# Load order and prelude order in a fused gated-attention and ternary-FFN kernel

### What does this kernel compute?

```python
# attention, x is (4, 1024, 256); H = 4 heads, HK = 64, HV = 128
q = (x @ Wq) * HK ** -0.5; k = x @ Wk; v = x @ Wv
g = log_sigmoid(x @ gk_w1 @ gk_w2 + gk_b) / 16.0      # low rank 16
S = exp(g_t)[:, None] * S + k_t[:, None] * v_t[None, :]; o_t = q_t @ S   # scan over t, per head
o = o * rsqrt(mean(o * o, -1) + eps) * rms_w
attn = (o * silu(x @ Wg)) @ Wo
x = layernorm(x + attn)
# FFN, hidden 1024, weights w* with per-row scales s*
h = silu((x @ w1.T) * s1) * ((x @ w2.T) * s2)
h = gelu((h @ h1.T) * s_h1); h = gelu((h @ h2.T) * s_h2)
x = layernorm(x + (h @ w3.T) * s3)
```

### Which lines change?

The x tile is loaded first. The low-rank gate weights, `gk_b` and `rms_w` are issued on ScalarE's queue instead of SyncE's. The rest of the attention weights comes as two transfers (v columns, gate columns), each split when it has landed. The copy of w1, w2, w3 into `dw` is issued only when w_o and rms_w have landed. In VectorE's program `wo_lo` moves behind the first gate and the first scaled q. The waits of TensorE and ScalarE are divided accordingly.

```diff
--- before.py
+++ after.py
@@ -212,7 +212,9 @@
         consts_in = sem("consts_in")
         gates_in = sem("gates_in")
         wqk_in = sem("wqk_in")
-        wrest_in = sem("wrest_in")
+        wv_in = sem("wv_in")
+        wg_in = sem("wg_in")
+        wo_in = sem("wo_in")
         w123_copied = sem("w123_copied")
         wh_copied = sem("wh_copied")
         w123_in = sem("w123_in")
@@ -331,19 +333,16 @@
 
         @block.sync
         def _(sp):
-            sp.dma_start(raw_gk1, gk1).then_inc(gates_in, 16)
-            for i in range(4):
-                sp.dma_start(gk2_raw[rank_rows(i), :], gk2).then_inc(gates_in, 16)
-            sp.dma_start(gkb_sb[:], gk_b).then_inc(gates_in, 16)
             sp.dma_start(xs[:], xT[0]).then_inc(x_in, 16)
             sp.dma_start(raw_attn[:, :, 0:2 * D], w_attn[:, :, 0:2 * D]).then_inc(wqk_in, 16)
-            sp.dma_start(raw_attn[:, :, 2 * D:], w_attn[:, :, 2 * D:]).then_inc(wrest_in, 16)
-            sp.dma_start(raw_o, w_o).then_inc(wrest_in, 16)
+            sp.dma_start(raw_attn[:, :, 2 * D:4 * D], w_attn[:, :, 2 * D:4 * D]).then_inc(wv_in, 16)
+            sp.dma_start(raw_attn[:, :, 4 * D:], w_attn[:, :, 4 * D:]).then_inc(wg_in, 16)
+            sp.dma_start(raw_o, w_o).then_inc(wo_in, 16)
             sp.dma_start(cst[:], consts).then_inc(consts_in, 16)
             sp.dma_start(masks[:], level_mask).then_inc(consts_in, 16)
-            sp.dma_start(rms[:], rms_w.rearrange("(p o) -> p o", o=1)).then_inc(consts_in, 16)
             sp.dma_start(w3s[:], w3_s.partition_broadcast(P)).then_inc(consts_in, 16)
             sp.dma_start(scales[:], s_in).then_inc(consts_in, 16)
+            sp.wait_ge(wo_in, 32)
             sp.dma_start(dw[:, 0:N123], w123).then_inc(w123_copied, 16)
             sp.wait_ge(w123_copied, 16)
 
@@ -570,7 +569,7 @@
                 nxt = lambda j: feature_group(g_next(t, j), j, t + 1)
                 if first:
                     pe.wait_ge(w_split, 2)
-                    pe.wait_ge(consts_in, 5 * 16)
+                    pe.wait_ge(consts_in, 4 * 16)
                 token_group(t, 0)
                 level(t, 0, first)
                 diag(t, first)
@@ -578,6 +577,8 @@
                 token_group(t, 2)
                 level(t, 1, first)
                 token_group(t, 3)
+                if first:
+                    pe.wait_ge(w_split, 3)
                 token_group(t, 4)
                 level(t, 2, first)
                 token_group(t, 5)
@@ -643,6 +644,7 @@
             for j in range(3, 7):
                 feature_group(j, j, 0)
             tile(0, first=True)
+            pe.wait_ge(w_split, 4)
             with pe.Fori(1, NT - 1) as t:
                 tile(t)
             tile(NT - 1, last=True)
@@ -810,10 +812,14 @@
                 nc.scalar.activation(ogt_hi[:].rearrange("p h c -> p (h c)"), ps[:, bank_x, :],
                                      ACT.Copy).then_inc(ogt_hi_out, 1)
 
-            def v_out(t, b):
+            def v_out(t, b, first=False):
+                if first and b == 2:
+                    act.wait_ge(w_split, 3)
                 evacuate(g_vg(t, b), 7 + b, v[:, b, :], ACT.Copy)
 
-            def gate_out(t, b):
+            def gate_out(t, b, first=False):
+                if first and b == 2:
+                    act.wait_ge(w_split, 4)
                 evacuate(g_vg(t, 4 + b), 11 + b, gate[:, b, :], ACT.Silu)
 
             def square(t, i):
@@ -865,7 +871,7 @@
                 v_out(t, 1)
                 if not first:
                     normed_heads(t - 1, 1)
-                v_out(t, 2)
+                v_out(t, 2, first)
                 if not first:
                     normed_heads(t - 1, 2)
                 v_out(t, 3)
@@ -874,7 +880,7 @@
                 gate_out(t, 0)
                 gate_out(t, 1)
                 round_piece(t, 2)
-                gate_out(t, 2)
+                gate_out(t, 2, first)
                 if not first:
                     hi_o(t - 1, 0)
                 gate_out(t, 3)
@@ -913,6 +919,11 @@
                 nxt(6)
                 square(t, 1)
 
+            act.dma_start(raw_gk1, gk1).then_inc(gates_in, 16)
+            for i in range(4):
+                act.dma_start(gk2_raw[rank_rows(i), :], gk2).then_inc(gates_in, 16)
+            act.dma_start(gkb_sb[:], gk_b).then_inc(gates_in, 16)
+            act.dma_start(rms[:], rms_w.rearrange("(p o) -> p o", o=1)).then_inc(wo_in, 16)
             act.preload_act_table_set("natural_log_exp_and_others")
             act.wait_ge(gates_in, 6 * 16)
             for j in range(3):
@@ -1255,20 +1266,26 @@
             nc.vector.tensor_tensor(wa_lo[:, :, 0:2 * D], raw_attn[:, :, 0:2 * D],
                                     wa_hi[:, :, 0:2 * D].bitcast(F32), ALU.subtract).then_inc(w_split, 1)
             low_rank(0)
-            dve.wait_ge(wrest_in, 32)
-            nc.vector.tensor_copy(wa_hi[:, :, 2 * D:], raw_attn[:, :, 2 * D:]).then_inc(w_hi, 1)
-            dve.wait_ge(consts_in, 5 * 16)
+
+            def split_part(arrived, cols, n):
+                dve.wait_ge(arrived, 16)
+                nc.vector.tensor_copy(wa_hi[:, :, cols], raw_attn[:, :, cols]).then_inc(w_hi, 1)
+                dve.wait_ge(w_hi, n)
+                nc.vector.tensor_tensor(wa_lo[:, :, cols], raw_attn[:, :, cols], wa_hi[:, :, cols].bitcast(F32),
+                                        ALU.subtract).then_inc(w_split, 1)
+
+            split_part(wv_in, slice(2 * D, 4 * D), 2)
+            split_part(wg_in, slice(4 * D, 6 * D), 3)
+            dve.wait_ge(wo_in, 32)
             nc.vector.tensor_scalar(wo_hi[:], raw_o, rms[:], None, ALU.mult).then_inc(w_hi, 1)
-            dve.wait_ge(w_hi, 3)
-            nc.vector.tensor_tensor(wa_lo[:, :, 2 * D:], raw_attn[:, :, 2 * D:],
-                                    wa_hi[:, :, 2 * D:].bitcast(F32), ALU.subtract)
-            nc.vector.scalar_tensor_tensor(wo_lo[:], raw_o, rms[:], wo_hi[:].bitcast(F32), ALU.mult,
-                                           ALU.subtract).then_inc(w_split, 1)
             neg_gate(0)
             dve.wait_ge(zeroed, 3)
             start_q(0, 0, 5)
             start_q(0, 1, 5)
-            dve.wait_ge(consts_in, 5 * 16)
+            dve.wait_ge(w_hi, 4)
+            nc.vector.scalar_tensor_tensor(wo_lo[:], raw_o, rms[:], wo_hi[:].bitcast(F32), ALU.mult,
+                                           ALU.subtract).then_inc(w_split, 1)
+            dve.wait_ge(consts_in, 4 * 16)
             tile(0, first=True)
             with dve.Fori(1, NT - 1) as t:
                 tile(t)
@@ -1363,7 +1380,7 @@
             nc.gpsimd.memset(gk1_b[:].bitcast(F32), 0.0).then_inc(zeroed, 1)
             nc.gpsimd.memset(att[:], 0.0).then_inc(zeroed, 1)
             nc.gpsimd.memset(state[:, 0, :, :], 0.0).then_inc(zeroed, 1)
-            pool.wait_ge(consts_in, 5 * 16)
+            pool.wait_ge(consts_in, 4 * 16)
 
             def totals(t, l):
```

### Where does the old version spend its time?

The page is one execution under the profiler, slowest core; times in us unless marked ns, Lnnn a source line. Parts: engine busy times, 40 slices in busy tenths (PEclk is TensorE's granted clock), DMA queues, the critical chain, the costliest instruction groups (busy, mean ns, idle before and its releaser), DMA issues.

```text
span 1092.0 us, 23612 instructions
## 1 busy us (share of the span) xinstructions
PE 1027.3 (94%) x9464; PEld 850.1 (78%) x9464; DVE 623.8 (57%) x1187; ACT 439.9 (40%) x722; POOL 34.2 (3%) x66
## 2 busy tenths in 40 slices
PE   6798999998889887999999999999999999999997
PEld 4676777777777676888888888888888888888886
DVE  5666778687878777534634624624625625535534
ACT  3446665655656643412512512512522522422421
POOL 2010101000010100000000000000000000000000
PEclk9899999999999998999999999999999999999999
DMA  7591211110110127000000000000000000000000
GB/s 253 219 317 30 66 46 58 46 59 32 59 65 26 47 64 292 1 1 1 20 0 1 19 0 0 19 0 0 19 0 0 19 0 0 19 0 1 20 1 21
DMA packets 16951, 50.28 MB, mean 46 GB/s; under 512 B 1744, under 2 KB 10384, under 8 KB 16144
## 3 DMA queue, kind: packets, MB, share of 16 engines
q1 hardware_dynamic: 16912, 49.72, 13.2%
HBM read 45.52 MB, written 15.73 MB: 56 GB/s over the span
## 4 chain that ended last, share of the span: by engine, by line
PE 79%; DVE 13%; DMA 3%; issue 2%; ACT 1%; SPq 1%; DVEq 0%; ACTq 0%
PE ps L659 53%; PE ps L406 11%; PE ps L737 5%; PE ps L461 5%; DMA stage<-dw 2%; PE ps L522 2%; DVE og L1125 1%; DVE state L1138 1%; DVE k L1029 1%; DVE att L1043 1%; DVE x L1094 1%; PE ps L557 1%; DVE ex L1118 1%; DVE x_lo L998 1%; DMA scales<-in_s_in 1%
## 5 line engine op out<-in xcount | busy, mean ns | idle before, releaser
L940 ACT ACTIVATE hf<-ps,scales 128x512 f32<-128x512 f32 x128 | 88.0, 688 | 342.3 <-PE ps L659 342.2
L659 PE MATMUL ps<-ha_hi,wh1r 128*128 128x512 f32 x512 | 200.0, 391 | 0.0
L659 PE MATMUL ps<-ha_lo,wh1r 128*128 128x512 f32 x512 | 199.3, 389 | 0.0
L659 PE MATMUL ps<-hb_lo,wh2r 128*128 128x512 f32 x512 | 199.2, 389 | 0.0
L659 PE MATMUL ps<-hb_hi,wh2r 128*128 128x512 f32 x512 | 199.2, 389 | 0.0
L1285 DVE CAST ha_hi<-hf 128x512 fp32r<-128x512 f32 x64 | 27.4, 428 | 158.2 <-ACT hf L940 158.2
L659 PEld LDWEIGHTS ps<-ha_hi,wh1r 128*128 128x128 f32 x512 | 96.1, 188 | 22.7 <-issue 1.9
L659 PEld LDWEIGHTS ps<-hb_hi,wh2r 128*128 128x128 f32 x512 | 96.1, 188 | 20.0
L659 PEld LDWEIGHTS ps<-hb_lo,wh2r 128*128 128x128 f32 x512 | 96.1, 188 | 19.9
L659 PEld LDWEIGHTS ps<-ha_lo,wh1r 128*128 128x128 f32 x512 | 96.1, 188 | 19.5
L659 PE MATMUL ps<-x1t_hi,w123r 128*128 128x512 f32 x256 | 102.5, 400 | 3.4 <-DVE x1t_lo L1161 3.4
(11 more groups left out here) (137 smaller groups left out, 1697.5 us busy)
## 6 DMA issues: line engine op xcount, KB each, us to landing
stage<-dw SPq DMA_DIRECT2D x32, 352.0 KB, 3.2
dw<-in_wh SPq DMA_DIRECT2D x2, 4096.0 KB, 30.7
xs<-in_xT SPq DMA_DIRECT2D x8, 512.0 KB, 3.8
xtok<-in_x SPq DMA_DIRECT2D x8, 512.0 KB, 3.8
wh1r<-dw SPq DMA_DIRECT2D x1, 4096.0 KB, 14.3
wh2r<-dw SPq DMA_DIRECT2D x1, 4096.0 KB, 15.0
out<-x SPq DMA_DIRECT2D x7, 512.0 KB, 2.9
dw<-in_w SPq DMA_DIRECT2D x1, 3072.0 KB, 15.2
```

The source lines that it names most:

```text
L659: last = nc.tensor.matmul(dst, as_is(w[:, c, m * P:(m + 1) * P]), as_is(half[:, c, :]), start=c == 0 and half is h_hi, stop=c == n - 1 and ...
L940: nc.scalar.activation(hf[:, m % 2, :], ps[:, m % 4, :], ACT.Gelu, scale=scales[:, layer + 1, m:m + 1]).then_inc(gelu_done, 1)
```

### How long did it take before?

| what | value |
|---|---|
| median of 3 runs (lowest to highest) | 1091.05 us (1089.6 to 1094.82) |
| the profiled execution: its time / its span | 1093.77 us / 1092.0 us |
| busy in the span: TensorE matmul / VectorE / ScalarE / GpSimd | 1027.3 / 623.8 / 439.9 / 34.2 us |
| 0 to 20 us: TensorE / VectorE / ScalarE busy | 13.94 / 11.90 / 7.30 us |
| mean granted TensorE clock | 0.986 of full |

### Faster or slower?

New time over old: 1.0027, so close to no change.

| kernel | median of 11 runs (lowest to highest) | ratio to the kernel before, 95% interval |
|---|---|---|
| before | 1091.79 us (1089.6 to 1094.82) | |
| changed | 1094.33 us (1093.24 to 1097.89) | 1.0027 [1.0015, 1.0039] |

What follows compares the result with a forecast made beforehand. TensorE was taken to bound the kernel (1027 of 1092 us busy), but transfers and VectorE the first 25 us, where the change acts. The sum 1091.05 - 3.0 was given as 1088; predicted 1088.3 us, range 1085.3 to 1091.5.

Steps and rivals of the forecast that it cites:

- loading x first gives little: Start of VectorE's prelude: VectorE waited for x only 0.28 us, having been splitting the low-rank gate weights, so little gain by itself.
- the weight loads as issued 2.8 us earlier: Prelude: weight loads issued about 2.8 us earlier; VectorE has split v and gate columns and scaled w_o by about 16.5 us.
- The gate ahead of the last weight split: VectorE in the first 25 us: gate starts when softplus ends, about 17.0 instead of 20.0 us, saving 3.0 us.
- The gain survives: Tile 1's 26.07 us stage transfer, behind 11 MB of bulk copies: VectorE triggers these about 3 us sooner, keeping the gain.
- the v evacuation just in time: ScalarE in tile 0: the weight copy lands within a microsecond of before, leaving v's evacuation just in time.
- the strongest way to a slower kernel: Weight copy held until w_o landed (about 11 us) could land later, stalling TensorE for banks in tile 0: about 1093 us.
- After tile 1 nothing changes: Tiles after tile 1: the change was claimed to alter nothing there, so no term was counted.

### Why was the prediction wrong?

The forecast was 1088.3 us, 3 us faster (its sum, 1091.05 - 3.0, gives 1088.05; the other 0.25 us had no term). Measured was 1094.33 us, 2.5 us slower, ratio 1.0027 [1.0015, 1.0039].

- **The failed step: the gate loads were taken to land when they had before.** I wrote that loading x first gives little, because VectorE splits the low-rank gate weights until x is there, and I counted the weight loads as issued 2.8 us earlier. I did not ask what the gate loads themselves then meet. They are 81 KB in six transfers, and VectorE's whole prelude waits for all six. In the kernel before they were issued ahead of everything else and landed at 4.83 us. Now x and 2 MB of weights are issued in the same 4 us, and they land at 10.74 us (9.34 us in a second execution). VectorE starts the split of x (`x_hi`) at 12.92 instead of 7.26 us. TensorE, idle for 8.11 us by then, computes the low-rank gate at half clock (granted 0.50 over 12 to 20 us, before 1.00), which adds 1.2 us on the way to the gate, and starts its first score products at 28.82 instead of 24.80 us. **This is the main cause of the measured outcome**: with the six loads put first on SyncE's queue again, and all else as changed, the kernel took 1091.06 us, ratio 0.9993 [0.9981, 1.0005]; with those six loads alone moved to ScalarE's queue in the kernel before, it took 1093.54 us, ratio 1.0020 [1.0007, 1.0033].

- **It is the company, not the queue.** With the loads on ScalarE's queue and SyncE made to wait for them, the 1 KB load of `gk_b` took 1.9 us and VectorE began at 4.96 us; beside the weight loads it took 7.4 us, as long as the 512 KB load of w_o issued on SyncE's queue 0.08 us before it. The Trainium skill has a reason for it in DMA: Bandwidth & Descriptors, section "Issuing engines are not separate DMA queues": transfers issued by different engines run on the same 16 DMA engines and interleave, and a second issuer saves only issue time. The traces agree in that the second queue did not keep the small loads clear of the large ones; they do not show by themselves where the two meet.

- **The gate ahead of the last weight split: right in its place, wrong in what it is worth.** I reckoned that the gate could start at 17.0 us instead of 20.0 us. With the gate loads first, VectorE had split the v and gate columns and scaled w_o by 16.34 us (I had put 16.5), the gate did start at 16.99 us, and the first score products came 2.9 us earlier. The 3.0 us are those of one trace, though: in a second execution of the kernel before softplus (ScalarE's part of the gate) ended at 18.59 us and the gate began at 19.60 us, which leaves 1.0 us. In the changed kernel this could not show: the gate waits for softplus, which ends at 23.9 us, and VectorE is idle for 0.95 us before it.

- **"The gain survives" was also too much.** I took the transfers behind to move along, and called the v evacuation just in time. With the prelude's new order alone, all loads on SyncE's queue in the old order (the rest of the attention weights in two transfers) and the copy not held, the kernel took 1090.66 us, ratio 0.9989 [0.9974, 1.0004], 1.4 us in place of 3. ScalarE stood idle for 7.04 us until the first stage piece had landed, and rounded it at 27.42 us, no earlier than before (27.27 us). v was evacuated behind that, and TensorE waited for its banks: its third score level started at 34.23 us, in three executions of the kernel before at 34.85 us on average. Part of that is a lower clock in this one trace, but at full clock in both kernels no more than 0.8 us were left there (32.71 us with the six loads first and all else as changed, 33.47 us before). So even with the gates in time the forecast of 3 us would have been double of the 1.4 us measured, whose interval does not even exclude no change; with the copy held as well, the gain was 0.2 us (1091.06 against 1091.28).

- **The held-back copy, which I named as the strongest way to a slower kernel, is not the cause here.** Its landing, which I put within a microsecond of before, came 1.4 us earlier (22.6 against 24.0 us). Without the hold the changed kernel took 1093.93 us, ratio 1.0021 [1.0008, 1.0034]. The copy takes 11.3 us alone and 16.0 us beside the loads, and lands at 22.6 or 22.1 us. The mechanism that I described for it is real, however: where SyncE waits for the gate loads before it issues x and the weights, the held copy is issued only at 16.07 us, the first stage piece is rounded at 30.57 us, and the kernel took 1094.31 us, ratio 1.0020 [1.0005, 1.0034], although VectorE began on its gate weights at 4.96 us.

- **A smaller cost that I could not have read from the rows: 0.13 us in each repeated tile.** "After tile 1 nothing changes" was wrong. The split of one cast and one subtraction into two of each puts two more instructions, with their waits, ahead of VectorE's loop. In all six traces of kernels with this longer program, in the loop an issue gap before `ogt_lo`, on the chain, is 0.16 to 0.17 us; in the five with the shorter one it is 0.04 us. Tiles 2 to 6 take 49.37 instead of 49.24 us in the first pair of traces, 49.35 to 49.37 us in the six and 49.22 to 49.27 us in the five. With the two splits merged again and nothing else undone the gap was 0.04 us and the tiles took 49.27 us. That is 0.7 us over five tiles, seen in the traces alone: no ratio is fine enough to show it. The loss of 1.0020 from moving the gate loads alone and these 0.7 us (0.0006 of 1092) add up to 1.0026, close to the measured 1.0027, but with intervals of 0.0012 to either side that is no proof; the changed kernel without the hold has both costs and measured 1.0021.

What stays open: whether the version in which SyncE waits for the gate loads owes all of its 1094.31 us to the late copy. Its chain runs through w_o, the copy and the first stage piece about 3 us later than that of the version with the six loads first on SyncE's queue, which took 1091.06 us; it was not tried without the hold. Nor do the runs show why two instructions ahead of a loop open a gap in it.

### What carries over to other kernels?

Ask of every early load what else is under way when it has to land, not only which queue issues it. Here the small loads that the whole prelude waits for had to go first and the large ones behind them, though the large ones were wanted soon; and no more than that, since making the large ones wait until the small had landed gave a slower kernel too (ratio 1.0020). When a step is taken off the chain, look up which wait ends next before counting its full time as won; here ScalarE then waited 7 us for a transfer. And compare several executions before reading a microsecond out of a single pair of traces: here one pair showed 0.7 us where the medians differ by 2.5.

### What did the runs show of the hardware?

- A load of 1 KB took 1.8 to 1.9 us from issue to landing when it was issued ahead of x and the weights, and 6.0 to 7.4 us with x and weights issued around it on the other queue. The 16 KB loads took 1.6 to 2.0 us and 3.9 to 4.7 us.
- The same loop text took 49.24 or 49.37 us per tile, by two instructions (with their two waits) more or fewer ahead of it on VectorE. The Trainium skill, Advanced Engine Details and Errata, section "ISA Cache", says that an engine's instruction cache has two lines of 256 instructions each. A gap at a fixed place of the program could come from that, but no run here shows that a cache line is what makes it.
- The granted TensorE clock differs between executions of one and the same kernel. In three of them TensorE had been idle for 3.10, 2.29 and 3.08 us before the first score products; the granted clock over 20 to 30 us was then 0.68, 1.00 and 0.83, a mixture of the 1.2 GHz level, at which 64 of these matmuls took 1.93 us, and the 2.4 GHz level, at which they took 1.14 us. It set the start of the second level anywhere between 29.46 and 32.29 us, and is part of why the spans of that kernel range from 1084.6 to 1092.0 us. In the changed kernel TensorE was idle for 8.11 and 6.81 us before its first products on x, and the granted clock over 12 to 20 us was 0.50 in both executions.
